# A two-layer recurrent and expert kernel: other orders for all engines, and products of ones ahead of 52 steps of TensorE

## The chip, the cores and the metric

The kernel runs on one core of a Trainium2 chip. Time is device time in microseconds (us). Five engines work side by side and meet at semaphores: TensorE (PE, with its weight loads as PEld), VectorE (DVE), ScalarE (ACT), GpSimd (POOL) and SyncE (SP), which issues most of the DMAs. The clock granted to TensorE has two levels here, 2.4 GHz (1.0 in the rows) and 1.2 GHz (0.5).

## The reference

Input x has 16 items (batch) of 512 tokens with 128 channels, all float32. Two layers follow one another:

```python
xn = layernorm(x)
s = L0_attn(xn)          # RWKV-6 mixing: shift, 5 low-rank mixes, r, k, v, g, decay, wkv scan, norm, Wo
g = silu(L0_ffn(xn))     # top-2 of 8 experts, silu(h1) * h2, softmax weights
x = x + s * g
xn = layernorm(x)
s = L1_attn(xn)          # softmax attention, 16 heads of 8, over the item's 512 tokens
g = silu(L1_ffn(xn))     # top-2 of 8 experts with sigmoid gates, plus a shared expert
x = x + s * g
```

Every expert has 256 hidden channels. All products of ones that the kernel computes are read by nobody.

## The kernel before, in words

The work is cut into steps, named (item, layer, kind, number). For layer 0 of an item PE does normT (transposes of the normalised x), route, mixin, five lora steps, decay, proj, value, then diag, pair, five level steps, cross128, cross256, cross512 (the scan in pieces of growing length), wkvsum, wkv, wkvT and finish. For layer 1 it does normT, qk, stack, attnv, then for four groups of four heads smax (scores for the row maximum, DVE reduces them), mrow (the maxima transposed), soft (scores again, transposed, ACT takes their exponential into probs), pv (probs by v) and headsT, at last outT and finish. Experts work on two items at once: rank counts the chosen experts, POOL scatters the tokens into DRAM (xs_d), SyncE fetches them, PE transposes them (xT) and runs up, gate and down for 12 pairs of blocks of 128 tokens, each block with weights loaded for its expert into a ring of four (wbuf); the results go to DRAM (ys_d) and POOL gathers them back.

Each engine runs all steps of all items in one fixed order. `due_times` gives each step a due time with a period of 150.11 us per item; `PLAN` is sorted by it. For each engine `order(engine)` sorts the steps by due time plus `LATER[engine][kind]` plus `NUDGE[engine][slot, step]`. Slots 0 and 1 are the first two items, 2 and 3 stand for the even and odd items in the middle, 4 and 5 are the last two. So a nudge of slot 2 or 3 moves a step in all middle items.

PSUM has six banks by use, each a single buffer: mix (layer 0), attn (layer 1), x (experts), s and st (scores, two products of 512 columns each), pv. A step that fills a bank first waits in `room` until the fill before it has been emptied. The numbers in those waits come from `BEFORE`, which counts the fills ahead of a step:

```python
for b in BANKS:
    filled_so_far = 0
    for s in PLAN:
        BEFORE[s, b] = filled_so_far
        filled_so_far += fills(s).count(b)
```

smax and soft multiply 32 rows at a time: pair 0 of a step uses rows 0 to 63, pair 1 rows 64 to 127, so an smax of one pair and a soft of the other use different rows of the array.

At the start PE runs `warm(VB, 5)`: five products of a broadcast column of ones with 512 columns of ones into bank pv. One such product also stands ahead of every layer-1 normT. A float32 product runs as two passes on PE, so the profile counts it twice.

## Time and profile before

| | us |
|---|---|
| median of 3 runs | 2428.26 |
| lowest and highest run | 2416.87, 2433.21 |
| profiled execution | 2414.0 |
| its span, first to last instruction | 2412.2 |
| mean granted clock of TensorE | 0.925 |

| engine | busy us | share of the span |
|---|---|---|
| PE | 2131.7 | 88% |
| PEld | 1359.3 | 56% |
| DVE | 1555.8 | 64% |
| ACT | 1159.5 | 48% |
| POOL | 1251.3 | 52% |

Busy time is the time in which at least one instruction of the engine ran. A row of the timeline merges instructions of one line and tile; what stands in brackets is the idle time of the engine before it and who ended it. All durations are from the profiled execution.

### The profile page before, as it was taken

The numbers are of one execution on the slowest core, as the hardware profiler recorded it, in microseconds if no ns is written. First come the engines' busy times: TensorE is split into PE (matmuls) and PEld (weight loads), VectorE is DVE, ScalarE is ACT, GpSimd is POOL, SyncE is SP. The second block draws the span as 40 slices with busy tenths as digits, with TensorE's granted clock in tenths as the row PEclk, the third lists the DMA queues.
The fourth block names the chain that finished last, engine by engine and source line by source line (L and its number), as shares of the span: only waits on it lengthen the run. The fifth ranks groups of instructions, "written<-read, shape, count | busy, mean of one in ns | idle before, by whom it ended". The sixth has DMA issues, their size and how long they took to land. (4 is left out here: it accounts for less than half of the span.)

```text
span 2412.2 us, 48934 instructions
## 1 busy us (share of the span) xinstructions
PE 2131.7 (88%) x16602; PEld 1359.3 (56%) x16602; DVE 1555.8 (64%) x3351; ACT 1159.5 (48%) x1877; POOL 1251.3 (52%) x1364
## 2 busy tenths in 40 slices
...
PEclk5697569999999999999999999999999999997696
...
GB/s 127 86 113 14 38 69 107 117 109 97 109 110 142 83 125 116 127 102 116 130 104 123 87 130 113 133 85 127 120 130 87 115 118 113 129 86 35 49 140 54
DMA packets 308755, 248.18 MB, mean 103 GB/s; under 512 B 31040, under 2 KB 300064, under 8 KB 308512
## 3 DMA queue, kind: packets, MB, share of 16 engines
...
## 5 line engine op out<-in xcount | busy, mean ns | idle before, releaser
L2090 DVE TENSOR_REDUCE rowmax<-bank_s 128x2 f32<-128x1024 f32 x508 | 619.6, 1220 | 226.4 <-PE bank_s L1536 225.0
L1707 ACT ACTIVATE probs<-bank_st 128x1024 f32<-128x1024 f32 x508 | 519.1, 1022 | 291.3 <-PE bank_st L1554 287.4
L1376 PE MATMUL bank_x<-xT_sb,wbuf 128*128 128x128 f32 x2944 | 435.9, 292 | 28.4 <-DVE hid L1972 15.5
L1376 PEld LDWEIGHTS bank_x<-xT_sb,wbuf 128*128 128x128 f32 x2944 | 377.2, 198 | 135.7 <-issue 52.2
L1851 POOL DMA_INDIRECT yg<-ys_d,index x256 | 256.9, 1004 | 308.0 <-issue 198.8
L1972 DVE SCALAR_TENSOR_TENSOR hid<-hid,bank_x 128x512 f32<-128x512 f32 x224 | 148.7, 664 | 232.0 <-ACT hid L1636 231.8
L1536 PE MATMUL bank_s<-ks,qs 32*128 32x512 f32 x1016 | 260.2, 507 | 21.6 <-DVE rowmax L2090 20.5
L1568 PE MATMUL bank_pv<-probs,v 128*32 128x512 f32 x2048 | 259.4, 626 | 19.7 <-ACT probs L1707 19.6
L1554 PE MATMUL bank_st<-qs,ks 32*128 32x512 f32 x1016 | 261.2, 509 | 14.4 <-ACT probs L1707 11.5
L1980 DVE TENSOR_TENSOR hid<-hid,bank_x 128x512 f32<-128x512 f32 x224 | 148.6, 664 | 133.9 <-PE bank_x L1376 115.0
L1394 PE MATMUL bank_x<-wbuf,hid 128*128 128x128 f32 x1472 | 212.5, 288 | 13.2 <-DVE hid L1980 12.6
L1769 POOL TENSOR_TENSOR pause_sb<-ones_sb,power_sb 128x8 f32<-128x8 f32 x128 | 214.6, 1676 | 4.5
L1394 PEld LDWEIGHTS bank_x<-wbuf,hid 128*128 128x128 f32 x1472 | 185.1, 195 | 55.9 <-DVE hid L1980 40.3
L1636 ACT ACTIVATE hid<-bank_x 128x512 f32<-128x512 f32 x224 | 130.1, 581 | 142.4 <-PE bank_x L1376 126.9
L1790 POOL TENSOR_TENSOR xmixT<-moved,xnT 128x512 f32<-128x512 f32 x80 | 87.3, 1091 | 204.6 <-DVE moved L2010 203.9
L1536 PEld LDWEIGHTS bank_s<-ks,qs 32*128 32x128 f32 x1016 | 97.2, 187 | 123.6 <-issue 54.0
L1839 POOL DMA_INDIRECT xs_d<-xn,index x128 | 128.5, 1004 | 67.6 <-DVE index L2200 40.8
L1554 PEld LDWEIGHTS bank_st<-qs,ks 32*128 32x128 f32 x1016 | 97.0, 187 | 107.5 <-issue 56.5
L1839 POOL DMA_INDIRECT xs_d<-xgate,index x128 | 132.2, 1033 | 33.9 <-POOL xgate L1833 25.3
L1643 ACT ACTIVATE y_sb<-bank_x 128x256 f32<-128x256 f32 x192 | 72.0, 375 | 148.0 <-PE bank_x L1394 144.8
L1568 PEld LDWEIGHTS bank_pv<-probs,v 128*32 128x32 f32 x2048 | 55.9, 112 | 130.7 <-issue 123.8
L1777 POOL TENSOR_TENSOR rstd<-vareps,power_sb 128x4 f32<-128x4 f32 x32 | 33.2, 1036 | 148.7 <-DVE vareps L1932 148.5
...
## 6 DMA issues: line engine op xcount, KB each, us to landing
wbuf<-up SPq DMA_DIRECT2D x368, 128.0 KB
wbuf<-gate SPq DMA_DIRECT2D x368, 128.0 KB
wbuf<-down SPq DMA_DIRECT2D x368, 128.0 KB
...
yg<-ys_d,index POOLq DMA_INDIRECT x256
```

The lines of the kernel that those rows point to most:

```text
L1376: last = mm(ps[:, (FT * i + f) * P:(FT * i + f + 1) * P], wbuf[:, load % WRING, part, f * P:(f + 1) * P], rows, start=True, stop=True)
L1394: last = mm(bank[XB][:, i * P:(i + 1) * P], hid[:, NUMBER[n, layer, "up", u] % HRING, (FT * i + f) * P:(FT * i + f + 1) * P], wbuf[:, load ...
L1536: last = mm(ps[:, i * T:(i + 1) * T], qs[rows, slot, q * P:(q + 1) * P], ks[rows, slot, :], start=True, stop=True)
L1554: last = mm(ps[:, i * T:(i + 1) * T], ks[rows, slot, k * P:(k + 1) * P], qs[rows, slot, :], start=True, stop=True)
L1568: last = mm(ps[32 * j:32 * j + 32, :], v1_all[:, k, (DK + 1) * (HG * g + j):(DK + 1) * (HG * g + j) + VCOLS], probs[:, pair_slot(n, g, k, ...
L1707: A(probs[:, pair_slot(n, g, k, pair)].rearrange("p i c -> p (i c)"), content(s, b)[:], ACT.Exp).then_inc(emptied[b], 1)
L1769: tt(pause_sb[:], ones_sb[:].to_broadcast([P, 8]), power_sb[:], ALU.pow).then_inc(rested, 1)
L1839: pool.indirect_dma_start(xs_d[layer][:, :], where, src, None).then_inc(scattered0 if layer == 0 else scattered1[piece % GRING], 16)
L1851: pool.indirect_dma_start(yg[layer][:, k, q, :], None, ys_d[layer][:, :], where).then_inc(gathered[layer], 16)
L1972: v.scalar_tensor_tensor(out=hid[:, i % HRING, 0:wide], in0=hid[:, i % HRING, 0:wide], scalar=1.0, in1=bank[XB][:, 0:wide], op0=ALU.add, o ...
L1980: v.tensor_tensor(hid[:, i % HRING, 0:wide], hid[:, i % HRING, 0:wide], ps[:, 0:wide], ALU.mult).then_inc(emptied[XB], 1)
L2090: v.reduce_max(peaks[:, PAIR * pair:PAIR * pair + PAIR, q], ps, AX).then_inc(emptied[b], 1)
```

## The change

Three edits are made.

First, `BEFORE` counts a bank's fills in PE's own order and no longer in the plan's. Secondly, all numbers of `NUDGE` are new, for each of the five engines; `LATER` and the due times stay. Thirdly, a table `IDLE` names 52 steps of PE with a count each, 246 in all: ahead of such a step, `idle` runs so many products of ones with 256 columns. 45 of the steps with 229 products belong to items 0 to 3, 7 with 17 products to items 14 and 15. For a step before the first pv or after the last headsT (`spare`) they go to bank pv with no wait; for any other step they go to the bank that the step fills, after the wait for that bank, and ahead of the step's waits for its data.

```diff
+IDLE_WIDE = 256
...
 NUDGE = {
     "pe": {
-        (0, 0, 'cross128'): 1.118, (0, 0, 'cross256'): 30.781, (0, 0, 'cross512', 0): 28.139, (0, 0, 'cross512', 1): 28.182, (0, 0, 'decay'): -0.136,
...
+IDLE = {
+    (0, 0, 'normT'): 18, (0, 0, 'route'): 1, (1, 0, 'normT'): 36, (1, 0, 'route'): 1, (0, 0, 'rank'): 3, (0, 0, 'xT', 0): 92,
+    (0, 0, 'up', 0): 1, (0, 0, 'gate', 0): 3, (0, 0, 'down', 0): 1, (0, 0, 'gate', 1): 3, (0, 0, 'down', 1): 1, (0, 0, 'up', 2): 1,
+    (0, 0, 'gate', 2): 3, (0, 0, 'down', 2): 1, (0, 0, 'up', 3): 1, (0, 0, 'lora', 1): 1, (0, 0, 'gate', 5): 1, (0, 0, 'gate', 6): 1,
+    (0, 0, 'diag'): 1, (0, 0, 'up', 9): 1, (0, 0, 'down', 9): 1, (0, 0, 'up', 11): 1, (0, 0, 'down', 11): 1, (0, 0, 'cross512', 0): 2,
+    (0, 0, 'cross512', 1): 1, (0, 0, 'wkvsum'): 1, (0, 0, 'wkv'): 1, (0, 0, 'wkvT'): 9, (0, 0, 'finish'): 3, (1, 0, 'mixin'): 10,
+    (0, 1, 'route'): 1, (0, 1, 'stack', 5, 0): 1, (1, 0, 'proj', 0): 1, (3, 0, 'normT'): 1, (2, 0, 'rank'): 1, (1, 0, 'proj', 3): 1,
+    (0, 1, 'smax', 1, 0, 0): 1, (0, 1, 'smax', 0, 3, 1): 1, (0, 1, 'smax', 1, 0, 1): 5, (0, 1, 'smax', 1, 1, 0): 1,
+    (0, 1, 'smax', 1, 1, 1): 4, (0, 1, 'smax', 1, 2, 0): 5, (0, 1, 'mrow', 1): 2, (0, 1, 'smax', 2, 0, 1): 2, (2, 0, 'xT', 0): 1,
+    (14, 1, 'rank'): 2, (14, 1, 'soft', 3, 0, 1): 4, (15, 1, 'soft', 0, 0, 1): 1, (14, 1, 'xT', 0): 1, (15, 1, 'soft', 3, 1, 1): 7,
+    (15, 1, 'outT'): 1, (15, 1, 'finish'): 1,
 }
...
-    for s in PLAN:
+    for s in order("pe"):
         BEFORE[s, b] = filled_so_far
...
+            pe_order = order("pe")
+            spare = {s for i, s in enumerate(pe_order) if i < pe_order.index((0, 1, "pv", 0, 0)) or i > pe_order.index((B - 1, 1, "headsT", NG - 1))}
+
+            def idle(s, count):
+
+                ps = bank[VB] if s in spare else room(s, fills(s)[0])
+                for _ in range(count):
+                    mm(ps[:, 0:IDLE_WIDE], ones_sb[:].to_broadcast([P, P]), ones_sb[:].to_broadcast([P, IDLE_WIDE]), start=True, stop=True)
+
             def step(s):
                 n, layer, kind, *which = s
                 misc = MISC[layer]
+                if s in IDLE:
+                    idle(s, IDLE[s])
```

The opening on PE before: warm-up, transposes and routing of items 0 and 1, the rank products, and the first expert products.

```order
L1317 MATMUL bank_pv<-ones_sb 128x512 x5
L1321 MATMUL bank_mix<-ident_sb,xn_0 128x128 x4
L1344 MATMUL bank_mix<-router_sb,xnT_0 128x8 x4
L1321 MATMUL bank_mix<-ident_sb,xn_1 128x128 x4
L1344 MATMUL bank_mix<-router_sb,xnT_1 128x8 x4
L1352 MATMUL bank_mix<-both,tri_sb 128x64
L1353 MATMUL bank_mix<-both,ones_sb 128x64
L1361 MATMUL bank_mix<-ident_sb,xs_sb 128x128 x4
L1376 MATMUL bank_x<-xT_sb,wbuf 128x128 x4
L1361 MATMUL bank_mix<-ident_sb,xs_sb 128x128 x4
```

The same place now (lines are 18 to 29 higher in the new file; L1349 is the product of ones):

```order
L1335 MATMUL bank_pv<-ones_sb 128x512 x5
L1349 MATMUL bank_pv<-ones_sb 128x256 x18
L1339 MATMUL bank_mix<-ident_sb,xn_0 128x128 x4
L1349 MATMUL bank_pv<-ones_sb 128x256
L1373 MATMUL bank_mix<-router_sb,xnT_0 128x8 x4
L1349 MATMUL bank_pv<-ones_sb 128x256 x36
L1339 MATMUL bank_mix<-ident_sb,xn_1 128x128 x4
L1349 MATMUL bank_pv<-ones_sb 128x256
L1373 MATMUL bank_mix<-router_sb,xnT_1 128x8 x4
L1349 MATMUL bank_pv<-ones_sb 128x256 x3
L1381 MATMUL bank_mix<-both,tri_sb 128x64
L1382 MATMUL bank_mix<-both,ones_sb 128x64
```

After these twelve rows the next one is the block of 92 ahead of the first xT transposes. The order of the real steps is the same; only the blocks are new.

The middle on PE before, softmax steps of an item beside the start of the next item's layer 1 (L1536 is smax, L1554 is soft):

```order
L1394 MATMUL bank_x<-wbuf,hid 128x128 x4
L1536 MATMUL bank_s<-ks,qs 128x512 x2
L1317 MATMUL bank_attn<-ones_sb 128x512
L1321 MATMUL bank_attn<-ident_sb,xn_0 128x128 x4
L1405 MATMUL bank_mix<-mixa,mix_sb 128x512
L1516 MATMUL bank_attn<-xnT,sq 128x512
L1536 MATMUL bank_s<-ks,qs 128x512 x2
L1376 MATMUL bank_x<-xT_sb,wbuf 128x128 x4
L1554 MATMUL bank_st<-qs,ks 128x512 x2
L1344 MATMUL bank_attn<-router_sb,xnT 128x8 x4
L1554 MATMUL bank_st<-qs,ks 128x512 x2
L1516 MATMUL bank_attn<-xnT,sq 128x512
```

The same place now (L1565 is smax, L1583 is soft):

```order
L1423 MATMUL bank_x<-wbuf,hid 128x128 x4
L1335 MATMUL bank_attn<-ones_sb 128x512
L1339 MATMUL bank_attn<-ident_sb,xn_0 128x128 x4
L1583 MATMUL bank_st<-qs,ks 128x512 x2
L1565 MATMUL bank_s<-ks,qs 128x512 x2
L1545 MATMUL bank_attn<-xnT,sq 128x512
L1405 MATMUL bank_x<-xT_sb,wbuf 128x128 x4
L1434 MATMUL bank_mix<-mixa,mix_sb 128x512
L1373 MATMUL bank_attn<-router_sb,xnT 128x8 x4
L1565 MATMUL bank_s<-ks,qs 128x512 x2
L1583 MATMUL bank_st<-qs,ks 128x512 x2
L1545 MATMUL bank_attn<-xnT,sq 128x512
```

Before, the smax and soft steps of these rows stand apart, with other products between a smax and a soft; now they stand as neighbouring pairs.

The last expert units on PE before (L1376 up and gate, L1394 down, L1568 pv, L1575 headsT):

```order
L1568 MATMUL bank_pv<-probs,v 32x512 x8
L1376 MATMUL bank_x<-xT_sb,wbuf 128x128 x4
L1554 MATMUL bank_s<-qs,ks 128x512 x2
L1554 MATMUL bank_st<-qs,ks 128x512 x2
L1394 MATMUL bank_x<-wbuf,hid 128x128 x4
L1575 MATMUL bank_attn<-ident_sb,oT 128x128 x4
L1376 MATMUL bank_x<-xT_sb,wbuf 128x128 x2
L1554 MATMUL bank_s<-qs,ks 128x512 x2
L1554 MATMUL bank_st<-qs,ks 128x512 x2
L1376 MATMUL bank_x<-xT_sb,wbuf 128x128 x2
L1554 MATMUL bank_s<-qs,ks 128x512 x2
L1394 MATMUL bank_x<-wbuf,hid 128x128 x2
```

Now (L1405 up and gate, L1423 down, L1597 pv, L1604 headsT):

```order
L1423 MATMUL bank_x<-wbuf,hid 128x128 x4
L1349 MATMUL bank_s<-ones_sb 128x256 x7
L1583 MATMUL bank_s<-qs,ks 128x512 x2
L1405 MATMUL bank_x<-xT_sb,wbuf 128x128 x8
L1583 MATMUL bank_st<-qs,ks 128x512 x2
L1423 MATMUL bank_x<-wbuf,hid 128x128 x4
L1405 MATMUL bank_x<-xT_sb,wbuf 128x128 x4
L1423 MATMUL bank_x<-wbuf,hid 128x128 x2
L1583 MATMUL bank_s<-qs,ks 128x512 x2
L1597 MATMUL bank_pv<-probs,v 32x512 x8
L1583 MATMUL bank_st<-qs,ks 128x512 x2
```

Seven products of ones stand ahead of a soft step, and pv and headsT have moved behind the last down.

## Rows read from the trace of the kernel before

**Rows 1.** The page, 40 slices of the span, granted clock of PE in tenths.

```profile
PEclk5697569999999999999999999999999999997696
```

**Rows 2.** Stages: start:end, length, busy (x count) PE PEld DVE ACT POOL, PEclk, DMA, GB/s.

```profile
72.40:101.80 29.40, 21.22 (x89) 18.38 (x90) 5.37 (x11) 4.03 (x8) 0.00 (x0) 0.56 0.20 58
101.80:186.00 84.20, 64.47 (x568) 46.77 (x567) 27.21 (x52) 23.39 (x48) 34.20 (x42) 0.93 0.39 114
186.00:203.00 17.00, 8.35 (x18) 4.37 (x19) 11.52 (x33) 4.22 (x7) 7.56 (x6) 0.51 0.05 13
220.00:310.00 90.00, 67.44 (x401) 37.22 (x402) 48.56 (x113) 21.74 (x35) 43.66 (x50) 0.59 0.11 35
310.00:343.00 33.00, 31.83 (x163) 23.25 (x163) 8.69 (x9) 11.81 (x22) 1.41 (x2) 0.50 0.14 44
400.00:2180.00 1780.00, 1693.94 (x13982) 1092.41 (x13984) 1279.04 (x2697) 967.39 (x1574) 1022.99 (x1122) 0.99 0.38 112
2180.00:2300.00 120.00, 94.97 (x490) 46.37 (x483) 64.24 (x132) 46.69 (x64) 57.24 (x60) 0.75 0.17 49
```

**Rows 3.** Timeline, weight loads of warm-up: start, length, engine, line, tile, count [idle before].

```profile
2.78 0.34 PEld L1317 LDWEIGHTS bank_pv<-ones_sb 128*128 128x128 f32 x1 [0.52 <-issue]
3.64 0.34 PEld L1317 LDWEIGHTS bank_pv<-ones_sb 128*128 128x128 f32 x1 [0.52 <-issue]
...
5.49 0.19 PEld L1317 LDWEIGHTS bank_pv<-ones_sb 128*128 128x128 f32 x1 [0.24 <-issue]
5.92 0.19 PEld L1317 LDWEIGHTS bank_pv<-ones_sb 128*128 128x128 f32 x1 [0.24 <-issue]
```

**Rows 4.** The same columns, PE, the opening.

```profile
9.32 0.63 PE L1321 MATMUL bank_mix<-ident_sb,xn 128*128 128x128 f32 x4 [1.95 <-DVE xn L1959]
...
30.05 1.11 PE L1321 MATMUL bank_mix<-ident_sb,xn 128*128 128x128 f32 x4 [16.10 <-DVE xn L1959]
31.94 1.85 PE L1344 MATMUL bank_mix<-router_sb,xnT 128*128 128x8 f32 x8 [0.78 <-ACT xnT L1614]
35.78 0.69 PE L1352 MATMUL bank_mix<-both,tri_sb 128*128 128x64 f32 x2 [2.00 <-DVE both L2131]
...
72.37 1.12 PE L1361 MATMUL bank_mix<-ident_sb,xs_sb 128*128 128x128 f32 x4 [35.47 <-DMA xs_sb<-xs_d]
```

**Rows 5.** PE, groups of the expert units at either clock.

```profile
83.19 2.07 PE L1376 MATMUL bank_x<-xT_sb,wbuf 128*128 128x128 f32 x8 [0.47 <-ACT y_sb L1643]
86.67 2.08 PE L1376 MATMUL bank_x<-xT_sb,wbuf 128*128 128x128 f32 x8 [1.41 <-DVE hid L1972]
...
141.71 1.16 PE L1394 MATMUL bank_x<-wbuf,hid 128*128 128x128 f32 x8
```

**Rows 6.** PE, the end of item 0's first layer.

```profile
189.32 1.11 PE L1321 MATMUL bank_mix<-ident_sb,kT 128*128 128x128 f32 x4 [4.53 <-DVE kT L2060]
192.06 2.08 PE L1512 MATMUL bank_mix<-sq,mixa 128*128 128x128 f32 x8 [1.63 <-DVE mixa L2065]
197.16 2.05 PE L1400 MATMUL bank_mix<-xxxT,mix_sb 128*128 128x512 f32 x2 [3.01 <-DVE expd L2075]
```

**Rows 7.** PE, score products together and alone, in the middle.

```profile
999.04 0.50 PE L1536 MATMUL bank_s<-ks,qs 32*128 32x512 f32 x2
999.05 0.50 PE L1554 MATMUL bank_st<-qs,ks 32*128 32x512 f32 x2
999.48 1.16 PE L1376 MATMUL bank_x<-xT_sb,wbuf 128*128 128x128 f32 x8
...
1017.96 0.50 PE L1554 MATMUL bank_st<-qs,ks 32*128 32x512 f32 x2
1018.39 1.16 PE L1512 MATMUL bank_mix<-sq,mixa 128*128 128x128 f32 x8
```

**Rows 8.** Waits of PE, 400 to 2180 us: who for whom, us in all, times, longest.

```profile
PE bank_s L1536 <- DVE rowmax L2090: 9.5, 15, 1.3
```

**Rows 9.** Timeline of POOL, the first of the last gathers.

```profile
2371.07 0.98 POOL L1851 DMA_INDIRECT yg<-ys_d,index  x1 [109.49 <-issue]
```

More of the change, by code:

```diff
@@ new lines @@
+        (4, 0, 'level', 4): 1.986, (4, 0, 'lora', 0): 0.298, (4, 0, 'lora', 1): 3.458, (4, 0, 'lora', 2): -0.806, (4, 0, 'lora', 3): -0.361,
+        (4, 0, 'lora', 4): 3.961, (4, 0, 'mixin'): -3.207, (4, 0, 'normT'): -0.884, (4, 0, 'pair'): 4.04, (4, 0, 'proj', 0): -1.426,
+        (4, 0, 'proj', 1): 0.293, (4, 0, 'proj', 3): 0.615, (4, 0, 'rank'): 0.614, (4, 0, 'route'): 1.713, (4, 0, 'up', 0): 3.045,
+        (4, 0, 'up', 1): -0.995, (4, 0, 'up', 2): 3.083, (4, 0, 'up', 3): 0.847, (4, 0, 'up', 4): 5.469, (4, 0, 'up', 5): 3.96,
@@ new lines @@
+        (4, 1, 'pv', 3, 0): 16.446, (4, 1, 'pv', 3, 1): 0.145, (4, 1, 'qk', 5): 0.719, (4, 1, 'qk', 6): 0.485, (4, 1, 'rank'): 3.181,
+        (4, 1, 'route'): 1.853, (4, 1, 'smax', 0, 0, 0): 0.58, (4, 1, 'smax', 0, 0, 1): -2.419, (4, 1, 'smax', 0, 1, 0): -6.295,
+        (4, 1, 'smax', 0, 1, 1): -4.35, (4, 1, 'smax', 0, 2, 0): -1.983, (4, 1, 'smax', 0, 2, 1): 6.027, (4, 1, 'smax', 0, 3, 0): 5.999,
+        (4, 1, 'smax', 0, 3, 1): 4.55, (4, 1, 'smax', 1, 0, 0): 1.532, (4, 1, 'smax', 1, 0, 1): 2.807, (4, 1, 'smax', 1, 1, 0): 8.255,
@@ new lines @@
+        (0, 1, 'place', 1): 5.826, (0, 1, 'place', 2): 4.517, (0, 1, 'place', 3): 4.506, (0, 1, 'qk', 5): -6.068, (0, 1, 'qk', 6): 9.206,
+        (0, 1, 'rank'): 6.231, (0, 1, 'route'): 8.201, (0, 1, 'smax', 0, 0, 0): 10.033, (0, 1, 'smax', 0, 0, 1): 12.711,
+        (0, 1, 'smax', 0, 1, 0): 11.246, (0, 1, 'smax', 0, 1, 1): 10.641, (0, 1, 'smax', 0, 2, 0): 2.089, (0, 1, 'smax', 0, 2, 1): 11.087,
+        (0, 1, 'smax', 0, 3, 0): 12.468, (0, 1, 'smax', 0, 3, 1): 9.142, (0, 1, 'smax', 1, 0, 0): 9.823, (0, 1, 'smax', 1, 0, 1): 6.801,
@@ new lines @@
+        (4, 1, 'rank'): -2.446, (4, 1, 'route'): 3.716, (4, 1, 'smax', 0, 0, 0): 2.047, (4, 1, 'smax', 0, 0, 1): -0.546,
+        (4, 1, 'smax', 0, 1, 0): -3.242, (4, 1, 'smax', 0, 1, 1): -3.115, (4, 1, 'smax', 0, 2, 0): 9.733, (4, 1, 'smax', 0, 2, 1): 7.472,
+        (4, 1, 'smax', 0, 3, 0): 4.187, (4, 1, 'smax', 0, 3, 1): 2.97, (4, 1, 'smax', 1, 0, 0): 1.769, (4, 1, 'smax', 1, 0, 1): 6.207,
+        (4, 1, 'smax', 1, 1, 0): 6.056, (4, 1, 'smax', 1, 1, 1): 6.868, (4, 1, 'smax', 1, 2, 0): 7.035, (4, 1, 'smax', 1, 2, 1): 4.419,
@@ new lines @@
+        (4, 0, 'weights', 15): 5.269, (4, 0, 'weights', 16): 0.02, (4, 0, 'weights', 17): 1.654, (4, 0, 'weights', 18): -11.911,
+        (4, 0, 'weights', 19): -5.265, (4, 0, 'weights', 20): -13.966, (4, 0, 'weights', 21): 6.284, (4, 0, 'weights', 22): -1.691,
+        (4, 0, 'yout', 0): 1.677, (4, 0, 'yout', 1): -7.997, (4, 0, 'yout', 2): 5.163, (4, 0, 'yout', 3): 34.674, (4, 0, 'yout', 4): -6.388,
+        (4, 0, 'yout', 5): -17.133, (4, 1, 'fetch', 0): -11.108, (4, 1, 'fetch', 1): -26.982, (4, 1, 'fetch', 2): -33.827,
@@ L947, with order @@
 PLAN = sorted(((n, *s) for n in range(B) for s in DUE[n % DUO]), key=due)
+def order(engine):
+    return sorted(PLAN, key=lambda s: due(s) + LATER[engine].get(s[2], 0.0) + NUDGE[engine].get((slot(s[0]), *s[1:]), 0.0))
 UPS = [s for s in PLAN if s[2] == "up"]
```

1121 lines of the change are left out of this document (550 added, 571 removed), and 124 rows, old and new, of the table NUDGE.

## The prediction

> **What bounds the kernel now.** I read the page's slices first, then busy time by stage, then TensorE's (PE's) timeline at the places that the change touches, and its waits in the middle. PE is the busiest engine, and the row of the granted clock in the page [rows 1] shows two places where PE isn't at its full 2.4 GHz: the first sixth and the last tenth of the run. The stages [rows 2] say what that costs. From 400 to 2180 us PE is busy 1693.94 of 1780 us at a clock of 0.99, while VectorE (DVE) has 1279.04 and every other engine less: this middle is bound by PE's own work, and 86 us of it are idle. From 72.4 to 101.8 PE works 21.22 us at 0.56, from 186 to 203 it works 8.35 us at 0.51, from 220 to 310 67.44 of 90 us at 0.59, and from 310 to 343 31.83 of 33 us at 0.50: there it is bound by its work at 1.2 GHz and nothing else. From 2180 to 2300 it is busy 94.97 of 120 us at 0.75. After the last expert product come two rounds of eight GpSimd gathers, the first at 2371.07 [rows 9], one round for each item; no clock of PE shortens them.
>
> **The numbering of bank fills** is worth nothing: in the old and in the new tables each bank's fills stand in PE's order as they stand in the plan, so every number a wait uses is the same.
>
> **Opening blocks (18, 1, 36, 1, 3 and 92 products): +6.1 us at their end.** The warm-up of five wide products shows the price: its weight loads come 0.86 us apart until 4.5 us (1.2 GHz), then 0.43 us apart [rows 3]. A wide product of 512 columns takes two of them, so one of 256 columns takes 0.43 us at 2.4 GHz and 0.86 us at 1.2. The same rows show that such products raise the clock. The 18 take 7.7 us from 6.8, so the transposes of 9.32 [rows 4] start at 14.5; nobody waits for that, since the next step is due only when x[1] has landed and been normalised, at 30.05. Routing done, the 36 run from about 18.2 for 15.5 us, to 33.7: 3.7 us late. Transposes and routing at 2.4 GHz give back 1.3 (1.11 and 1.85 us at half speed before, 0.6 and about 1.0 at full), the rank step's 3 products (1.3 us) fit its wait of 2.00 us, so the rank starts 2.4 us late and, at full speed itself, ends 2.1 late, near 39. The tokens' scatter and fetch follow it, so they land at 74.5 instead of 72.37. The 92 take 39.6 us, until 78.6, which is later: +6.1. Ends: 0 if the blocks just fit, +67 if they run at half speed (below).
>
> **First expert units: -10.** A group of eight 128-column passes takes 2.07 or 2.08 us there and 1.16 at full clock, as at 141.71 [rows 5]. The 21.22 us become about 11. The products fit the waits: 1 (0.43 us) in 0.47, 3 (1.29) in 1.41 [rows 5].
>
> **To 203 us: -5.7.** The clock's 0.93 between 101.8 and 186 means 14% of it at half speed, 9 us of work, of which half comes back (4.5); I take 2.8, as the mixing chain waits for other engines there. From 186 to 203 half of 8.35 is 4.2; 9 products (3.9 us) fit a wait of 4.53, 3 (1.3) one of 1.63, but 10 (4.3) stand in one of 3.01 [rows 6]: +1.3, so -2.9. At 203 us the kernel is 9.6 us ahead.
>
> **203 to 343: -15.** The change puts 27 products (11.6 us) into this stretch's waits. If they hold the clock up, 310 to 343 gives half of 31.83, 16 us, less what the other engines then want: I take 10. From 220 to 310 about 55 of the 67.44 us are at half speed; half is 27, but 22.6 us are idle already, and shorter products mostly lengthen waits for row maxima and GpSimd: I take 5. Ends: 0 and -43. With the above, -25 for the front.
>
> **Steady items: -28.** The score products of the two softmax passes (smax into bank s, soft into bank st) use two of four row groups each. Where one of each follows directly with other rows, they run together: starts at 999.04 and 999.05, the next product 0.44 us after; alone one takes 0.43 as well (1017.96 to 1018.39) [rows 7]. So each neighbouring pair saves 0.43 us of PE. In the plan's PE order I counted 368 such pairs before and 433 now, 64 of the 65 in items 2 to 13. Not every pair meets, as one bank may be late: nine in ten give -25. Fills of the same bank with one row between fall from 37 to 11 in about the same items; they are what waits for row maxima, 9.5 us in all [rows 8]; I take 3 of it. PE is the bound here, so both count in full. Other engines' orders were moved to match; DVE has 28% spare. Ends: 0 and -37.
>
> **End: -3.** From 2180 to 2300 half of the time is at 1.2 GHz, 47 us of work, 23 to gain at most, but only 8 products stand there and each first waits for its step's own bank, so they can't start early. In the last units 7 products (3.0 us) are added ahead of the last down product, and a pv group (1.9) and transposes (0.6) are moved behind it: even. SyncE's queue issues the first fetches ahead of the second weights; those have until the second unit, about 8 us, so nothing.
>
> **Sum.** -25 - 28 - 3 = -56 us: 2414.0 for the profiled execution becomes 2358. The median of the runs before is 14.3 us above that execution, so against it I forecast **2372 us**.
>
> In the Trainium skill, TensorE: Matmul & The Clock Gate, "HAM oscillation", the cold penalty is the throttled time times (1 - 1.2/2.4). A mean clock of 0.925 is 15% of the span at half speed, 362 us, and an estimate by that page is 181 us to gain; the stages show why I don't take it, since over half of those 362 us pass with PE idle or behind others.
>
> **Rivals.** (a) The forecast, 0.52. (b) The clock falls again after 220 us as before, since single products are little against work of 32 or 64 rows: for it speaks that it stayed at 0.50 from 310 to 343 with PE never idle; against it, that the fall came after gaps which now hold products. Then -9.6 and -28: 2391, chance 0.26. (c) The steady gain doesn't come: DVE or ScalarE become late for the pairs, PE's idle 86 us grow by what its work shrinks. Then -28 from the clock alone, or less: 2400 to 2415, chance 0.13. (d) Slower: the opening blocks run at 1.2 GHz. Price: 18, 36 and 92 products at 0.86 us are 15.5, 31 and 79 us, the last ending near 141 instead of 72.4: +69, with -28 in the middle 2469. It turns on the clock between 10 and 72 us; the warm-up's rows speak against it. Chance 0.05. (e) All work at half speed is on the path and is cured: 19 + 8 + 55 + 32 + 47 = 161 us, half is 80, with -28: 2320. This is what the page's rule amounts to once idle time is left out; the idle share between 220 and 310 speaks against it. Chance 0.04.
>
> **Range.** 2340 to 2406 holds (a) with its bounds, (b), and part of (c). A median of this kernel tells about 1% (24 us) from no change. Faster by over 1% are (a), (b) and (e) but for their upper edges: 0.79. Within 1%: most of (c) and those edges, 0.15. Slower: (d) and the worst of (c), 0.06.
>
> **What would show it.** Opening: granted clock 1.0 from 5 us on, the first token transposes near 78 us with PE not idle before them. If they start at 74 the blocks were cheaper; if past 90, (d). Later the groups of eight passes up to 343 us take 1.16 us and not 2.07 if the clock holds, and that stretch is shorter. Middle: smax and soft rows that start together rise by some 60, PE's busy time between 400 and 2180 falls though its instructions don't, and an item takes 2 us less. If that busy time falls and the idle time grows as much, it is (c). I am wrong if the middle isn't shorter, or if the opening costs more than the units after it give back.

## The result

The changed kernel takes 2364.49 us (median of 4 runs, 2355.36 to 2370.4) against 2422.57 us for the kernel before (4 runs); the ratio is 0.9756, with an interval of 0.9720 to 0.9793. It is faster by 58 us where 56 were forecast, and the median lies 7.5 us below the forecast time of 2372 us. The profiled executions say the same: a span of 2356.8 us against 2412.2, 55.4 us less. The sum was right by luck: its terms, as the traces and runs below show, were off in both directions and cancelled.

The page of the changed kernel, TensorE's busy tenths and its granted clock in 40 slices; the second row answers to [rows 1]:

```profile
PE   9998899999999999999999999999999999998884
PEclk9999889999999999999999999999999999997796
```

The first sixth is now nearly at full clock; the last tenth isn't. To see where the time went, both traces are cut at the same work and not at the same time. GpSimd's gathers come in 32 rounds of eight (one for each item and layer), and I cut at the start of the last gather of rounds 1, 2, 3, 5 and 29. Rounds 5 to 29 are twelve items. Stages of the kernel before (start:end, length, busy time of PE, PEld, DVE, ACT and POOL with instruction counts, PE's clock, DMA share, GB/s):

```profile
0.00:188.70 188.70, 98.73 (x693) 73.40 (x693) 48.21 (x170) 30.31 (x61) 61.82 (x71) 0.73 0.36 105
188.70:219.50 30.80, 20.77 (x58) 9.56 (x58) 22.12 (x65) 9.17 (x16) 18.56 (x17) 0.77 0.06 18
219.50:473.60 254.10, 224.57 (x1625) 141.18 (x1625) 150.38 (x310) 108.11 (x175) 114.64 (x134) 0.79 0.24 73
473.60:620.50 146.90, 136.41 (x1037) 88.41 (x1037) 97.80 (x241) 70.92 (x117) 75.61 (x78) 0.93 0.36 106
620.50:2197.70 1577.20, 1500.25 (x12348) 962.85 (x12340) 1142.43 (x2411) 859.91 (x1394) 914.38 (x999) 0.99 0.38 113
2197.70:2412.20 214.50, 150.97 (x852) 83.86 (x850) 94.85 (x160) 81.09 (x114) 66.32 (x68) 0.78 0.25 75
```

The same stages of the changed kernel:

```profile
0.00:182.60 182.60, 168.52 (x1079) 131.15 (x1079) 50.42 (x172) 32.90 (x65) 61.93 (x70) 0.99 0.36 109
182.60:213.40 30.80, 26.32 (x92) 13.80 (x92) 20.92 (x90) 7.27 (x12) 18.89 (x17) 0.91 0.07 17
213.40:438.10 224.70, 209.53 (x1648) 135.05 (x1648) 144.49 (x280) 104.87 (x173) 111.90 (x132) 0.93 0.28 85
438.10:569.40 131.30, 123.41 (x1017) 78.53 (x1017) 95.95 (x222) 68.67 (x115) 75.73 (x78) 1.00 0.38 113
569.40:2131.90 1562.50, 1480.57 (x12397) 960.21 (x12393) 1141.90 (x2428) 866.21 (x1399) 912.89 (x998) 0.99 0.38 114
2131.90:2356.80 224.90, 167.79 (x872) 94.27 (x872) 95.25 (x163) 81.36 (x114) 67.24 (x69) 0.78 0.25 72
```

Read the lengths first: 6.1 us less to round 1, none to round 2, then 29.4 and 15.6 less; the middle of twelve items is 14.7 us shorter, and the end is 10.4 us longer. So 51 us come from the first 620, 15 from the middle, and 10 are given back.

How much of each is clock? I took the same view in windows of 1 us (2 us in the middle) and split TensorE's time in three. **Loss at 1.2 GHz** is half of the busy time in windows at half clock; **work** is the rest of its busy time, so what it would be at 2.4 GHz; the remainder is **idle**. In us, for the profiled execution of each kernel (the experiments' names are explained below):

| kernel | stretch | length | work | loss at 1.2 GHz | idle |
|---|---|---|---|---|---|
| before | start to round 5 | 620.5 | 403.5 | 76.9 | 140.1 |
| changed | | 569.4 | 507.9 | 19.8 | 41.9 |
| e1, orders only | | 588.9 | 401.4 | 58.0 | 129.6 |
| e2, products only | | 617.9 | 509.3 | 48.4 | 60.2 |
| e4, opening blocks only | | 598.7 | 465.7 | 58.6 | 74.3 |
| e5, no opening blocks | | 571.5 | 441.3 | 31.0 | 99.2 |
| before | rounds 5 to 29 | 1577.2 | 1489.4 | 10.6 | 77.2 |
| changed | | 1562.5 | 1468.7 | 11.7 | 82.1 |
| e10, pairs apart | | 1660.9 | 1522.5 | 46.3 | 92.1 |
| e12, pairs in before | | 1635.0 | 1472.3 | 49.8 | 112.9 |
| before | round 29 to the end | 214.5 | 124.2 | 26.8 | 63.5 |
| changed | | 224.9 | 131.8 | 36.0 | 57.1 |
| e1, orders only | | 216.6 | 124.7 | 31.6 | 60.3 |
| e4, opening blocks only | | 224.7 | 124.3 | 40.3 | 60.1 |
| e6, no products at the end | | 216.3 | 124.9 | 30.4 | 61.0 |

Executions of one kernel differ by up to some 30 us (the kernel before took 2404.7 to 2435.73 us in one series). Verdicts on kernels go by medians and ratios; the traces tell where. Each ratio is to runs of the kernel before in the same series, whose medians were 2419.64 to 2423.3 us. One slow execution of the kernel before, at a granted clock of 0.568 (3266.72 us), is left out of them.

### The profile page after: what moved, and what is told of

Its sections match the earlier page's. It is cut to its first block, busy times and chain, and to the rows that moved or that the text cites. A ratio compares the mean times of both kernels' runs of the same rounds, so it can differ in the third digit from the quotient of the medians.

```text
span 2356.8 us, 49918 instructions
## 1 busy us (share of the span) xinstructions
PE 2176.1 (92%) x17094; PEld 1413.0 (60%) x17094; DVE 1548.9 (66%) x3351; ACT 1161.3 (49%) x1877; POOL 1248.6 (53%) x1364
## 4 chain that ended last, share of the span: by engine, by line
PE 53%; DVE 11%; issue 5%; ACT 4%; POOL 4%; DMA 2%; SPq 2%; ACTq 0%; POOLq 0%; DVEq 0%
PE bank_x L1405 10%; PE bank_pv L1597 7%; PE bank_x L1423 5%; PE bank_mix L1475 5%; PE bank_s L1565 3%; PE bank_st L1583 3%; DVE rowmax L2119 2%; PE bank_x L1396 2%; POOL yg L1880 2%; DMA xs_sb<-xs_d 1%; PE bank_mix L1434 1%; DVE hid L2001 1%; DVE hid L2009 1%; PE bank_x L1417 1%; PE bank_attn L1604 1%
## 5 line engine op out<-in xcount | busy, mean ns | idle before, releaser
L1405 PE MATMUL bank_x<-xT_sb,wbuf 128*128 128x128 f32 x2944 | 423.0, 286 | 20.4 <-DVE hid L2001 11.1
L1405 PEld LDWEIGHTS bank_x<-xT_sb,wbuf 128*128 128x128 f32 x2944 | 368.9, 193 | 111.6 <-issue 42.2
L1565 PE MATMUL bank_s<-ks,qs 32*128 32x512 f32 x1016 | 257.0, 501 | 17.4 <-DVE rowmax L2119 16.6
L1583 PE MATMUL bank_st<-qs,ks 32*128 32x512 f32 x1016 | 257.8, 503 | 5.4 <-ACT probs L1736 5.1
L1597 PE MATMUL bank_pv<-probs,v 128*32 128x512 f32 x2048 | 255.4, 618 | 5.9 <-ACT probs L1736 5.9
L1423 PE MATMUL bank_x<-wbuf,hid 128*128 128x128 f32 x1472 | 213.1, 288 | 11.5 <-DVE hid L2009 11.0
L1423 PEld LDWEIGHTS bank_x<-wbuf,hid 128*128 128x128 f32 x1472 | 183.9, 195 | 63.4 <-DVE hid L2009 42.1
L1565 PEld LDWEIGHTS bank_s<-ks,qs 32*128 32x128 f32 x1016 | 95.7, 184 | 120.3 <-issue 49.1
L1583 PEld LDWEIGHTS bank_st<-qs,ks 32*128 32x128 f32 x1016 | 95.6, 184 | 98.4 <-issue 53.2
L1597 PEld LDWEIGHTS bank_pv<-probs,v 128*32 128x32 f32 x2048 | 55.9, 112 | 114.9 <-issue 108.7
L1349 PE MATMUL bank_pv<-ones_sb 128*128 128x256 f32 x460 | 112.4, 391 | 0.0
```

Of the source, the lines that this page charges most:

```text
L1405: last = mm(ps[:, (FT * i + f) * P:(FT * i + f + 1) * P], wbuf[:, load % WRING, part, f * P:(f + 1) * P], rows, start=True, stop=True)
L1423: last = mm(bank[XB][:, i * P:(i + 1) * P], hid[:, NUMBER[n, layer, "up", u] % HRING, (FT * i + f) * P:(FT * i + f + 1) * P], wbuf[:, load ...
L1565: last = mm(ps[:, i * T:(i + 1) * T], qs[rows, slot, q * P:(q + 1) * P], ks[rows, slot, :], start=True, stop=True)
L1583: last = mm(ps[:, i * T:(i + 1) * T], ks[rows, slot, k * P:(k + 1) * P], qs[rows, slot, :], start=True, stop=True)
L1597: last = mm(ps[32 * j:32 * j + 32, :], v1_all[:, k, (DK + 1) * (HG * g + j):(DK + 1) * (HG * g + j) + VCOLS], probs[:, pair_slot(n, g, k, ...
```

## The experiments

**First question: products or orders?** Four kernels, each with a part of the change. The table `IDLE` is emptied (e1), the old numbers of `NUDGE` are put back with the products kept (e2), only the six opening entries of `IDLE` are kept (e4), or all but these (e5):

```diff
 # e1
-IDLE = {(0, 0, 'normT'): 18, ...}
+IDLE = {}
 # e2
-NUDGE = {the new numbers}
+NUDGE = {the numbers of the kernel before}
 # e4: IDLE keeps only
+    (0, 0, 'normT'): 18, (0, 0, 'route'): 1, (1, 0, 'normT'): 36, (1, 0, 'route'): 1, (0, 0, 'rank'): 3, (0, 0, 'xT', 0): 92
 # e5: IDLE keeps all but these six
```

> The changed kernel with an empty table of products: all engines have the new orders, and no product of ones is added. Theory A (the gain of the first 570 us comes from the clock that the products hold up, the new orders give only the middle its 15 us): the gathers of the front come when they did before the change, within 8 us (the second layer's of item 2 near 620 us), the granted clock from 220 to 343 us stays near 0.55, the middle of twelve items is 12 to 18 us shorter, and the time is 10 to 20 us below before, ratio 0.992 to 0.996. Theory B (the new orders of items 0 to 3 shorten the front, whatever the clock does): the front is over 20 us ahead at 570 us, and the ratio is 0.975 to 0.985.

> The 246 products of ones with the old orders of all engines. Theory A: granted clock 0.8 or more from 203 to 343 us, the front about 40 to 50 us ahead at 600 us, the middle as before, and the time 35 to 50 us below before, ratio 0.979 to 0.985. Theory B: the front gains only the 6 us that it has at 203 us, ratio 0.995 to 1.000. Both: the number of smax and soft rows that start together is the old one, 676 of 1024.

> The changed kernel with only the six opening blocks (18, 1, 36, 1, 3 and 92 products), none later. If the clock, once up, is held by real work until 186 us but falls in the gaps after it (the forecast's view), the kernel is as the changed one to 186 us and loses most of what the changed one gained from 203 to 570: granted clock near 0.6 from 220 to 310 and time 2390 to 2400 us, ratio 0.987 to 0.992. Rival: the opening blocks alone hold the clock, ratio 0.974 to 0.978. Second rival: without the small products the clock falls already in the first expert units, between 82 and 100 us, and the opening's 9.6 us of delay are lost: ratio 0.993 to 1.000.

> The changed kernel without the six opening blocks, with all 95 later products. The tokens' transposes start near 72 us again, 9.6 us earlier than in the changed kernel. View 1 (the later products raise the clock themselves within some units): after 100 us it runs like the changed kernel, and since the opening blocks cost 9.6 us and gave back about 11, the time is the changed kernel's within 5 us, ratio 0.974 to 0.978. View 2 (the opening is what brings the clock up, and the small products only hold it): the clock stays near 0.55 to 130 us, those units take the products at 0.86 us each on top, and the time is 8 to 20 us above the changed kernel's, ratio 0.979 to 0.984.

| kernel | median us | ratio | interval |
|---|---|---|---|
| e1, orders only | 2365.31 | 0.9783 | 0.9735 to 0.9831 |
| e2, products only | 2413.69 | 0.9967 | 0.9941 to 0.9992 |
| e4, opening blocks only | 2387.27 | 0.9877 | 0.9822 to 0.9931 |
| e5, no opening blocks | 2365.65 | 0.9787 | 0.9721 to 0.9853 |

Theory A of these expectations was the prediction's own, and it falls: the new orders without a single added product have nearly all of the gain, and the products on the old orders give 0.3%. The stages of e1 from round 2 to 3 and from 3 to 5:

```profile
218.70:457.00 238.30, 213.60 (x1586) 134.17 (x1587) 142.84 (x279) 104.69 (x172) 111.94 (x132) 0.82 0.26 80
457.00:588.90 131.90, 124.16 (x1023) 79.10 (x1021) 96.62 (x222) 69.08 (x117) 75.77 (x79) 1.00 0.39 113
```

and the same of e2:

```profile
217.60:470.90 253.30, 228.38 (x1677) 145.40 (x1677) 150.26 (x310) 107.75 (x175) 114.52 (x134) 0.85 0.24 74
470.90:617.90 147.00, 136.87 (x1040) 88.42 (x1037) 97.89 (x241) 70.86 (x117) 75.64 (x79) 0.93 0.36 106
```

From round 3 to 5 the kernel before and e2 have 0.93 and take 147 us; with the new orders the clock is 1.00 and the stretch takes 132. None of these kernels has an added product there. That the old orders lose time there isn't the chance of one execution: e12 below, whose first items have them too, has 0.93 as well from 500 to 600 us and reaches round 5 at 624.2 us. To round 5 the new orders are worth 31.6 us: 18.9 of loss at 1.2 GHz, 10.5 of idle time and 2.1 of work. So Theory B is right with an addition: the orders shorten the front, and more than half of that is clock that they keep without added products.

In e2 the three terms nearly cancel: to round 5 the loss falls by 28.5 us and the idle time by 79.9, but the products are 105.8 us more work, and 2.7 are left. On the new orders the later products do pay: from e1 to e5 the loss falls by 27.0 us and the idle time by 30.4 for 39.9 more of work, and round 5 comes 17.4 us earlier. But e5 has the 17 products at the end as well, and its last stretch took 225.0 us against e1's 216.6. In the medians e1, e5 and the changed kernel are even (2365.31, 2365.65 and 2364.49 us): the table of products as a whole adds nothing clear to the new orders.

The opening blocks are another matter. In e4 round 1 comes at 195.1 us where e1 has it at 185.4, since the blocks' delay stays and the clock falls between the units all the same (101 to 108, 152 to 162 and 176 to 210 us). The ratio is at the low edge of the forecast's view, whose clock near 0.6 from 220 to 310 us is 0.69; but the median is 22 us above e1's. Of the 17 us between their profiled executions 10 lie before round 5; 8 lie behind round 29, far from the blocks. The same blocks with the small products behind them (the changed kernel) are even with no blocks at all (e5). The blocks cost their delay and give it back only if later products hold what they raised.

**Second question: what did the opening and the end cost?** In the changed kernel's opening (PE: start, length, line, tile, count, idle before):

```profile
8.00 8.00 PE L1349 MATMUL bank_pv<-ones_sb 128*128 128x256 f32 x36
19.47 17.59 PE L1349 MATMUL bank_pv<-ones_sb 128*128 128x256 f32 x72
41.80 40.29 PE L1349 MATMUL bank_pv<-ones_sb 128*128 128x256 f32 x184
81.93 0.60 PE L1390 MATMUL bank_mix<-ident_sb,xs_sb 128*128 128x128 f32 x4
```

and its windows from 20 to 24 us:

```profile
20.00:22.00 2.00, 2.00 (x6) 1.64 (x5) 1.46 (x16) 0.20 (x1) 0.00 (x0) 0.50 1.01 290
22.00:24.00 2.00, 2.00 (x7) 1.59 (x6) 0.00 (x0) 0.00 (x0) 0.00 (x0) 0.64 0.99 265
```

The blocks are longer than what they cover. The 36 end at 37 us where the transposes could run at 30, and take 17.6 us instead of 15.5, since the clock falls once behind the wait ahead of the routing. The 92 end 4 us after the tokens, whose fetch is issued at 74.6 and lands 2.7 us later. Three kernels cut them, drop the 17 products of items 14 and 15, or both:

```diff
 # e3 and e9
-    (1, 0, 'normT'): 36, (0, 0, 'xT', 0): 92,
+    (1, 0, 'normT'): 19, (0, 0, 'xT', 0): 80,
 # e6 and e9
-    (14, 1, 'rank'): 2, (14, 1, 'soft', 3, 0, 1): 4, (15, 1, 'soft', 0, 0, 1): 1, (14, 1, 'xT', 0): 1, (15, 1, 'soft', 3, 1, 1): 7,
-    (15, 1, 'outT'): 1, (15, 1, 'finish'): 1,
```

> The changed kernel with the opening blocks cut to their waits: 19 products instead of 36 ahead of the second transposes, 80 instead of 92 ahead of the first tokens' transposes. Theory C (the blocks overrun what they cover: x[1] is ready at 30 us and the 36 end at 37, the tokens are there at 77.7 and the 92 end at 82): the rank starts near 34 us instead of 41, the tokens' transposes near 71 to 73 us instead of 81.9, everything behind is 8 to 11 us earlier, ratio 0.970 to 0.973 with the profiled execution near 2348. Rival: the whole front moves, but the clock then falls at another place and the gain is lost, ratio 0.974 to 0.979.

> The changed kernel without the 7 steps with 17 products in items 14 and 15. Theory D (they are pure cost: 7.3 us of work on a path bound by TensorE, and the clock there doesn't rise): from the second layer's gathers of item 13 to the end 216 to 218 us instead of 224.9, the time 7 to 9 us less, ratio 0.970 to 0.974. Rival: in the run with the opening alone, which has none of them either, this stretch was 224.7 us at a lower clock; then nothing is gained, ratio 0.974 to 0.978.

> Both: opening blocks of 19 and 80, none of the 17 products at the end. If C and D hold and add up: 16 to 18 us below the changed kernel, near 2347 us, ratio 0.967 to 0.970. If only one holds: 0.970 to 0.974. If neither, 0.975 or more.

| kernel | median us | ratio | interval |
|---|---|---|---|
| e3, short blocks | 2359.16 | 0.9718 | 0.9677 to 0.9758 |
| e6, no products at the end | 2357.27 | 0.9735 | 0.9709 to 0.9762 |
| e9, both | 2347.36 | 0.9678 | 0.9655 to 0.9702 |

In e3 the tokens' transposes start at 73.26 us, 8.7 earlier than in the changed kernel, and round 1 is 7.3 us earlier, just under Theory C's 8 to 11; by round 5 it is 5.3. Its interval alone doesn't part it from the rival; in the profiled execution some 8 us were lost again in the middle. In e6 the last stretch takes 216.3 us, Theory D's number, with 6.9 us less work and 5.6 less loss; its ratio is in Theory D's range, though its interval also holds part of the rival's. Together (e9) they are 17 us below the changed kernel, as C and D added up, and beyond its interval. That the products raise no clock at the end is seen in the table above: 36.0 us of loss with them, 30.4 without. But e4, which has none there either, lost 40.3, so only the 7 us of work are certain, and what the clock does in the last items differs between executions. Over all kernels with the new orders the last stretch is 220.1 to 225.0 us in the four profiles with the 17 products (the changed kernel, e3, e5, e10), and in five without them (e1, e4, e6, e9, e11) 213.8 to 218.5 and once 224.7.

**Third question: what is a pair worth?** In items 2 to 13 every second neighbouring pair of smax and soft is taken apart, on TensorE alone (`WORK` holds all kinds of step that TensorE runs, `APART` eight of them: expert, projection, scan-level, low-rank and score-operand steps):

```diff
+    if engine == "pe":
+        own = [i for i, s in enumerate(steps) if s[2] in WORK]
+        seen = 0
+        for i, j, k in zip(own, own[1:], own[2:]):
+            a, b, c = steps[i], steps[j], steps[k]
+            if {a[2], b[2]} == {"smax", "soft"} and c[2] in APART and 2 <= a[0] < B - 2:
+                seen += 1
+                if seen % 2 == 0:
+                    steps.remove(b)
+                    steps.insert(steps.index(c) + 1, b)
```

> The changed kernel with every second neighbouring pair of a smax and a soft step in items 2 to 13 taken apart on TensorE: its second step moves behind the next expert, projection, scan-level or score-operand step. Of 347 neighbouring pairs 244 are left. Forecast's price, 0.43 us for each pair: 103 pairs, +44 us, ratio 0.993 to 0.996. Price read from the two traces, 19.8 us of the score rows' own time for 67 more common starts, 0.30 us: +31 us, ratio 0.987 to 0.990. Price in the span of the middle (14.7 us for 67, 0.22): +23 us, ratio 0.984 to 0.987. If the pairs are worth nothing because other engines bound the middle: 0.975 to 0.978.

It took 2456.84 us, ratio 1.0132 (1.0106 to 1.0157): 92 us above the changed kernel, beyond every expectation. The table splits it: between rounds 5 and 29 it is 98.4 us longer, 53.8 of it work, 34.6 loss at 1.2 GHz and 10.0 idle. The trace has 253 neighbouring pairs there instead of 352, so a pair apart costs 0.54 us of work, somewhat more than the forecast's 0.43, and the falls of the clock that follow cost another 0.35. As only TensorE was given another order, part of this can be a poorer fit with the other engines' orders, as in the next kernel; its waits hardly changed, though: 12 over 1 us in this stretch instead of 9, the longest 1.9 us instead of 2.4. The clock fell 14 times there instead of 5, four times for some 14 us. Two windows of e10, ahead of the last of these four and in it:

```profile
1943.00:1950.00 7.00, 6.14 (x90) 3.85 (x82) 4.33 (x7) 2.31 (x7) 2.84 (x4) 0.97 0.02 5
1950.00:1964.00 14.00, 13.34 (x65) 8.15 (x66) 2.41 (x5) 6.56 (x13) 4.33 (x5) 0.53 0.49 146
```

So taking pairs apart cost more than the time in which they overlap.

The other way round, pairs were made in the kernel before, on TensorE alone (`FIRST`, `LAST` and `REACH` are 2, 14 and 4; `APART` is here every kind but smax, soft, mrow and pv; `meet` wants an smax and a soft of different rows):

```diff
+        own = [s for s in steps if s[2] in WORK]
+        paired = {s for a, b in zip(own, own[1:]) if meet(a, b) for s in (a, b)}
+        for i, a in enumerate(own):
+            j = i + 1
+            while j < min(i + REACH, len(own) - 1) and own[j][2] in APART:
+                j += 1
+            b = own[min(j, len(own) - 1)]
+            if j > i + 1 and meet(a, b) and a not in paired and b not in paired and FIRST <= a[0] < LAST:
+                paired |= {a, b}
+                steps.remove(a)
+                steps.insert(steps.index(b), a)
```

> The kernel before, its numbers and every other engine's order as they were, with one rule added for TensorE: in items 2 to 13 a lone smax or soft step is moved behind up to three expert, projection, scan or operand steps if the next score step after them is of the other kind and of the other rows. Neighbouring pairs of other rows rise from 282 to 334 (the changed kernel has 345), neighbours of any rows from 309 to 345 (347). Theory F (the middle's gain is the pairing on TensorE alone): 36 new neighbours at 0.43 us and 16 from the same to other rows at 0.26 us, about 20 us less work and the middle of twelve items 15 us shorter as in the changed kernel, 2405 to 2410 us, ratio 0.991 to 0.995. Rival (pairing needs the other engines' orders moved with it, since ScalarE and VectorE then get their scores at the wrong time): TensorE's own time falls, its idle time rises by as much, ratio 0.998 to 1.003. Second rival (pairs keep the clock up as well, as the kernel with pairs taken apart suggests): over 25 us less, ratio below 0.990.

2474.19 us, ratio 1.0226 (1.0194 to 1.0258): slower than the kernel before by 54 us, which no theory expected. Between rounds 5 and 29 its work is 17.1 us less, close to the 20 of Theory F. But idle time grows by 35.7 us and the loss at 1.2 GHz by 39.2. Waits of PE in that kernel, 620 to 2200 us (who for whom, us in all, times, longest):

```profile
PE bank_x L1420 <- DVE hid L2006: 14.8, 19, 1.8
PE bank_mix L1472 <- DVE xxxT L2066: 11.3, 5, 2.3
PE bank_s L1562 <- DVE rowmax L2116: 10.1, 16, 1.7
PE bank_attn L1551 <- DVE qk_lo L2109: 9.1, 6, 1.5
```

and of the kernel before for the first of them:

```profile
PE bank_x L1394 <- DVE hid L1980: 6.2, 16, 1.5
```

The row maxima cost about what they did in [rows 8]; it is the expert products, the attention operands and the scan that now wait for VectorE. The reason can be seen in the scan of item 5. In the kernel before, TensorE ran the step (4, 1, 'smax', 1, 2, 0) ahead of the first level step of item 5; e12 moves it behind that step, to make a pair. VectorE's order is the old one: it takes the maxima of this smax first and then copies what the level step gave into xxxT. Rows of e12 (TensorE and VectorE):

```profile
848.47 0.50 PE L1562 MATMUL bank_s<-ks,qs 32*128 32x512 f32 x2
849.01 1.23 DVE L2116 TENSOR_REDUCE rowmax<-bank_s 128x2 f32<-128x1024 f32 x1 [1.24 <-PE bank_s L1562]
850.15 0.68 DVE L1998 SCALAR_TENSOR_TENSOR hid<-hid,bank_x 128x512 f32<-128x512 f32 x1
850.75 0.71 DVE L2066 COPY_PREDICATED xxxT<-masks_sb,bank_mix 128x512 f32<-128x512 int32 x1
851.61 1.86 PE L1472 MATMUL bank_mix<-rk_odd 64*64 64x64 f32 x32 [2.27 <-DVE xxxT L2066]
```

VectorE stands idle for 1.24 us until the moved scores are there, and the next level step waits 2.27 us for what comes behind them. In the kernel before the same copy starts at 838.16 us and the next level step at 839.14, with no wait for it, and no wait between rounds 5 and 29 is over 1.5 us. Behind this wait e12's clock falls for some 10 us (852 to 862), and it falls again for 10 to 20 us behind the waits of the same kind at 1125, 1405 and 1678 us. The first rival named the waits, but they came to twice the work saved, and with the clock's falls behind them they made a loss. So here a new order of one engine without the others' orders moved with it was worth nothing; the change moved all five. The new orders on one engine alone, or in some items only, weren't run. Which of the new numbers keeps the clock up in the front is therefore open.

**Fourth question: what brings the clock down in a busy stretch?** The changed kernel and e9 fall to 1.2 GHz at about the same place, in the softmax of item 0 (283 to 307 and 271 to 305 us). Some of the changed kernel's rows of PE just ahead of it:

```profile
273.54 1.92 PE L1597 MATMUL bank_pv<-probs,v 128*32 128x512 f32 x16 [1.25 <-ACT probs L1736]
...
276.75 1.41 PE L1489 MATMUL bank_mix<-rk_odd 64*64 64x64 f32 x16
278.09 0.50 PE L1565 MATMUL bank_s<-ks,qs 32*128 32x512 f32 x2
...
280.10 0.47 PE L1554 MATMUL bank_attn<-qk_hi,select_sb 128*128 128x512 f32 x1 [0.41 <-ACT qs L1721]
...
281.48 0.50 PE L1583 MATMUL bank_st<-qs,ks 32*128 32x512 f32 x2 [0.68 <-ACT probs L1736]
...
283.15 0.79 PE L1583 MATMUL bank_st<-qs,ks 32*128 32x512 f32 x2 [0.94 <-ACT probs L1736]
```

Much of this is score steps of 32 rows, most of them single, and scan products of 64 rows, with waits of at most 1.25 us between them; from 283 us everything is at half speed. e11 is e9 with 8 products there:

```diff
+    (0, 1, 'soft', 0, 3, 0): 2, (1, 0, 'cross128'): 2, (0, 1, 'stack', 5, 3): 1, (0, 1, 'stack', 6, 3): 1, (0, 1, 'smax', 2, 2, 1): 2,
```

> The kernel with short opening blocks and no products at the end, plus 8 products ahead of five steps of TensorE, in the place where its clock fell to 1.2 GHz for some 20 us although it was nearly always busy (around 275 to 300 us: steps there use a quarter or a half of the rows, between waits of 0.3 to 1.3 us). They are 3.4 us of work, of which the waits can take about 2.8. Theory E (a fall comes after a stretch of such light work, and full-width products in it avert it): granted clock 0.9 or more from 260 to 310 us, 7 to 10 us less than the kernel without them, ratio 0.963 to 0.966. Rival (the fall only moves on, as its light work comes anyway): the fall is there within 30 us of the old place, and the time is the same or 3 us more, ratio 0.967 to 0.970.

2332.53 us, ratio 0.9655 (0.9630 to 0.9680). The median is 14.8 us below e9's, but the ratios are only 0.0023 apart (5.6 us) and their intervals overlap, so the whole times alone don't settle it. The traces do, for this place. Windows of e9:

```profile
260.00:275.00 15.00, 13.04 (x93) 5.91 (x92) 5.05 (x7) 8.76 (x17) 8.19 (x9) 0.74 0.37 111
275.00:290.00 15.00, 14.08 (x45) 9.99 (x44) 5.04 (x9) 3.15 (x5) 0.00 (x0) 0.50 0.06 17
290.00:305.00 15.00, 14.40 (x101) 11.09 (x100) 2.11 (x4) 4.37 (x8) 0.00 (x0) 0.51 0.17 54
```

and of e11:

```profile
260.00:275.00 15.00, 12.76 (x102) 7.36 (x102) 5.04 (x7) 8.64 (x17) 7.91 (x9) 1.00 0.34 107
275.00:290.00 15.00, 14.00 (x116) 10.15 (x116) 6.24 (x10) 6.24 (x10) 0.00 (x0) 1.00 0.16 49
290.00:305.00 15.00, 14.92 (x131) 9.72 (x132) 11.41 (x30) 8.21 (x12) 2.71 (x2) 1.00 0.32 103
```

PE is as busy in both, yet it gets through 349 matmul records instead of 239. From round 2 to 3 e11 takes 216.4 us and e9 228.0: 6.5 us more work, 18 us less loss. And it isn't one execution against another: six profiled kernels have the new orders and the small products but not these 8 (the changed kernel, e3, e5, e6, e9, e10). All six have this fall, their clock from 270 to 300 us is 0.51 to 0.71, and they take 223.7 to 229.2 us from round 2 to 3. The two that have the 8 (e11 and e13 below) have 1.00 there and take 216.4 and 216.8. So the 8 products gain some 9 us in this stretch, which is Theory E's 7 to 10. Just ahead of the fall stands the stretch of 275 to 283 us, in the changed kernel:

```profile
275.00:283.00 8.00, 5.79 (x41) 2.97 (x34) 2.53 (x4) 6.74 (x14) 3.67 (x5) 0.99 0.58 178
```

and in e11:

```profile
275.00:283.00 8.00, 7.61 (x43) 5.24 (x42) 3.73 (x7) 3.27 (x5) 0.00 (x0) 1.00 0.11 33
```

So the products fill waits and add full-width work at once, and e11 doesn't tell the two apart. e10 does in part: its idle share in the middle is 5.5%, the changed kernel's 5.3%, and its loss is four times as large; there it is mainly the kind of work that changed. That the kind of work brings the clock down is thus likely and not shown. e11 is the fastest kernel of the study, 32 us below the changed one.

The last kernel puts 27 more products into the waits of the last items:

```diff
+    (12, 1, 'finish'): 2, (15, 0, 'wkvT'): 3, (15, 0, 'finish'): 2, (14, 1, 'headsT', 1): 1, (15, 1, 'qk', 6): 2, (15, 1, 'route'): 2, (14, 1, 'rank'): 3,
+    (15, 1, 'up', 0): 1, (13, 1, 'finish'): 4, (15, 1, 'up', 1): 1, (15, 1, 'stack', 5, 1): 1, (15, 1, 'gate', 1): 1, (14, 1, 'headsT', 3): 2, (14, 1, 'outT'): 2,
```

> The kernel with short opening blocks and 8 more products at 270 us, plus 27 products ahead of 14 steps of items 12 to 15, each where TensorE waits 0.3 to 2 us for data in the stretch in which its clock falls again and again (from some 200 us before the end to some 120 before it). They are 11.6 us of work against about 12 us of such waits. Theory E (products in the waits of a stretch of light work keep the clock up, wherever it lies): from 2110 us to the end 205 us or less instead of 213.8, 6 to 15 us less in all, ratio 0.958 to 0.963. Rival (the end is set by the chain through GpSimd, ScalarE and VectorE of the last two items, so that a faster TensorE only waits longer): the clock is up and the time is the same, 0.964 to 0.967. Second rival (they cost as the 17 did, since TensorE stands in the way of that chain): ratio 0.967 to 0.971.

2343.97 us, ratio 0.9678 (0.9654 to 0.9702): no gain, and 11 us above e11 in the median, in the second rival's range, though the intervals overlap. From round 29 on it takes 217.6 us where e11 takes 213.8. The loss at 1.2 GHz does fall, from 29.2 to 21.9 us, but work rises by 12.7 and idle time only falls from 59.6 to 57.9. The waits didn't take the products. A likely reason, not shown, is that with few items left the engines work in a chain, so that what PE does late makes the next wait begin later. The other 12 us between the profiled executions lie between rounds 5 and 29, where the instructions are the same but for the first two of the new products: there the loss is 8.5 us in e11 and 18.2 in e13. So only some 4 us can be put to the products at the end.

## Why the prediction was right, and where it wasn't

**The sum**: -56 us forecast, -55.4 in the profiled execution, -58 in the median. That they agree is luck. The front was forecast at -25 and gave -51; the steady items were forecast at -28 and gave -15, the end at -3 and gave +10: 26 us too little in one place, 26 too much in the others. And the front's gain came in the main from a cause that the prediction doesn't name.

- *Numbering of bank fills*: taken as nothing. It wasn't run alone, but its reason holds in the code: in the old and in the new tables each bank's fills come in the same sequence in the plan and in PE's order.
- *Opening blocks, +6.1*: measured +9.6 (72.37 [rows 4] to 81.93). The price of a product at full clock was right (184 passes in 40.29 us are 0.44 for each product), but not that the clock stays up: it fell for 3 us at 20 us, and the rank products began at 41.3 us, where 38.2 was reckoned. The blocks overrun what they cover, which the prediction saw, and e3 took 8.7 us of it back.
- *First expert units, -10*: the groups of eight take 1.16 us as forecast, and the mixing chain starts at 102.9 us against 101.8 before, so of the 9.6 us of delay 8.5 were given back. That the small products have a part in this is seen in e4, where the clock falls at 101 us without them.
- *To 203 us, -5.7*: with the terms ahead of it a lead of 9.6 us was forecast; rounds 1 and 2 show 6.1. The missing 3.5 us are the opening's; from the mixing chain, 1.1 us late, to round 1 the gain is 7.2.
- *203 to 343 us, -15, with ends 0 and -43*: this failed. From round 1 to 3 (188.7 to 473.6 us before) the gain is 29 us, twice the term though inside its ends, and from round 3 to 5 another 16 us, for which the prediction has no term of its own. The step that failed is the cause: the prediction lets the change act here only by the 27 products in this stretch's waits ("If they hold the clock up"). The new orders in the first items were priced at nothing, and they alone bring 28 of the 45 us there (e1), by a clock that falls less and by fewer waits; the products add 17. The prediction had read the new orders only in the middle and at the end.
- *Steady items, -28*: measured -14.7, inside its ends, half of the term. That PE bounds the middle was right: e10 shows it. The work term was 25 and came to 20.7. Common starts of smax and soft rose from 270 to 337 steps between rounds 5 and 29, as many as counted. But not each of them was a lone step before. In items 2 to 13 neighbours of any rows rise from 309 to 347, those on different rows from 282 to 345: 25 of the new pairs were neighbours on the same rows, and such neighbours overlap already. Three rows of the kernel before show a soft and a smax of this kind done in 0.66 us:

```profile
1100.88 0.50 PE L1554 MATMUL bank_st<-qs,ks 32*128 32x512 f32 x2
1101.21 0.39 PE L1536 MATMUL bank_s<-ks,qs 32*128 32x512 f32 x2
1101.54 1.43 PE L1446 MATMUL bank_mix<-mixa 64*64 64x64 f32 x32
```

  So 38 new neighbours gain 0.43 us each and the 25 changed ones some 0.22, in all 22 us, which is close to the 20.7 measured. The other 3 us of the term, for fewer waits for row maxima, didn't come: idle time rose by 4.9.
- *End, -3*: measured +10.4. "Even" was wrong: there are 7.6 us more work (the 17 products), 9.2 more loss and 6.4 less idle. The prediction had weighed the 7 products against the work moved behind the last down; e1 with the new orders alone is 2.1 us above the kernel before here, and e6 is 8.6 below the changed kernel.

**The rivals**: (b), the clock falls again after 220 us, happened in short pieces and once for 24 us (283 to 307); the loss between rounds 1 and 3 is 18.1 us and was 48.7. (c) had a part of the truth in the middle, with idle time up by 4.9. (d) needed half clock in the whole opening; it was 3.4 us of 182. (e) priced a full cure at 80 us, from 161 us of work at half speed in five stages. Over the whole span before it was 229 us, with a loss of 114.3, of which 47 went (67.5 now). So most of the 362 us at half clock passed with PE at work, more than (e) had counted. In the Trainium skill, TensorE: Matmul & The Clock Gate, "HAM oscillation", the penalty is half of the throttled time; the columns of losses above count only the part in which PE worked. In the Trainium skill that section ties a fall to waits between bursts. e12, whose long falls come behind waits of 2.3 us, agrees; e10, with four times the loss at nearly the same idle share, doesn't fit it so well.
